# Narrow attention in a four-layer transformer chain: probabilities divided before their transpose, two heads per 32 rows of context

## The diff under test

In the 20 narrow attentions VectorE sums each unit of exponentials and inverts the sums, GpSimd multiplies the probabilities by them, and only then are they transposed, as the wide attention did before. ScalarE evicts all transposes. V now puts a head's 16 columns into one half of its 32, zeros into the other, and the products of an even and an odd head accumulate in the same 32 rows, so that the context is 128x256, already divided and in the layout that E3 reads. E1 has two transposes and exists only in attentions 0 and 1, where VectorE now adds the residual in the same instruction; E2 is gone. The constants load in two parts, the identity first, and the loads of x move ahead of w_q. `PLACES` is rewritten for all engines (not shown), with the new steps in it.

```diff
-def turned_by(u):
-    return "ACT" if wide(u // UNITS) or u % 2 else "DVE"
...
-        O, OnT, Y, xc = ring(2, "O", [P, D]), ring(1, "OnT", [P, D]), ring(2, "Y", [P, D]), ring(2, "xc", [P, D])
+        OnT, Y, xc = ring(2, "OnT", [P, D]), ring(2, "Y", [P, D]), ring(2, "xc", [P, D])
...
+        def own_columns(v):
+
+
+            return v[:, :, :].rearrange("p (i s) (q d) -> p i (s q) d", s=2, d=DK)[:, :, 0::3, :]
+
+        def pairs(ap):
+            return ap.rearrange("p (i s d) -> p i s d", s=2, d=DK)
...
-            sp.dma_start(C[:, :], consts[:, :]).then_inc(consts_in, 16)
+            sp.dma_start(C[:, 0:P], consts[:, 0:P]).then_inc(ident_in, 16)
             load_x(0)
             load_weight("k0")
+            sp.dma_start(C[:, P:C_COLS], consts[:, P:C_COLS]).then_inc(consts_in, 16)
+            for b in range(1, LANES):
+                load_x(b)
             load_weight("q0")
-            load_x(1)
             load_weight("v0")
-            for b in range(2, LANES):
-                load_x(b)
...
-                    for b in range(4):
-                        for t in range(4):
-                            h = 4 * b + t
-                            u = UNITS * n + h % HU // 2
-                            p, at = Pr[P_HOME[("turned", u)]], heads_of(u).index(h) * P
-                            last = pe.matmul(tile_of(it)[32 * t:32 * t + 32, b * P:(b + 1) * P],
-                                             on_ring(V16, "value", n)[:, h, :], p[:, at:at + P], start=True,
-                                             stop=True, skip_group_check=True)
+                    for c in range(KC):
+                        for parity_of in range(2):
+                            for t in range(4):
+                                h = HU * c + 2 * t + parity_of
+                                u = UNITS * n + t
+                                p, at = Pr[P_HOME[("turned", u)]], heads_of(u).index(h) * P
+                                last = pe.matmul(tile_of(it)[32 * t:32 * t + 32, c * P:(c + 1) * P],
+                                                 on_ring(V16, "value", n)[:, h, :], p[:, at:at + P],
+                                                 start=(parity_of == 0), stop=(parity_of == 1), skip_group_check=True)
                     last.then_inc(tile_full, 1)
                 elif kind == "TP":
                     u = it[1]
-                    if wide(u // UNITS):
-                        pe.wait_ge(wide_norm, done("scale", u))
-                    else:
-                        pe.wait_ge(probs, done("exp", u))
+                    pe.wait_ge(p_scaled, done("scale", u))
                     turn(tile_of(it), Pr[P_HOME[("exp", u)]], UH).then_inc(tile_full, 1)
...
-                    turn(tile_of(it), on_ring(OT, "context", ("PV", n)), 4).then_inc(tile_full, 1)
-                elif kind == "E2":
-
-                    n = it[1]
-                    evicted(("E1", n))
-                    turn(tile_of(it), on_ring(O, "e1", n), KC).then_inc(tile_full, 1)
+                    turn(tile_of(it), on_ring(OnT, "narrow_pv", n), KC).then_inc(tile_full, 1)
                 elif kind == "E3":
                     n = it[1]
...
                         parts = [part for h in range(2)
                                  for part in split(on_ring(OT, "context", ("PVW", 2 * n + h)), 4)]
                     else:
-                        evicted(("E2", n))
-                        parts = split(on_ring(OnT, "e2", n), KC)
+                        evicted(("PV", n))
+                        parts = split(on_ring(OnT, "narrow_pv", n), KC)
...
-                    act.activation(v[:, :, 0:DK], tile_of(it)[:, 0:D].rearrange("p (h d) -> p h d", d=DK),
-                                   ACT.Copy).then_inc(tile_act, 1)
+                    act.activation(own_columns(v), pairs(tile_of(it)[:, 0:D]), ACT.Copy).then_inc(tile_act, 1)
...
-                elif kind in ("PV", "PVW"):
+                elif kind == "PVW":
                     i, o = AT["context"][it], on_ring(OT, "context", it)
                     if i >= len(OT):
-                        before = INDEX["context"][i - len(OT)]
-                        reader = ("E1", before[1]) if before[0] == "PV" else ("E3", before[1] // 2)
-                        act.wait_ge(tile_full, done("tile", reader))
+                        act.wait_ge(tile_full, done("tile", ("E3", INDEX["context"][i - len(OT)][1] // 2)))
                     act.activation(o[:, :], tile_of(it)[:, :], ACT.Copy).then_inc(tile_act, 1)
-                elif kind == "E2":
-
-                    n = it[1]
-                    i = AT["e2"][n]
+                elif kind == "PV":
+
+                    n = it[1]
+                    i = AT["narrow_pv"][n]
                     if i >= len(OnT):
-                        act.wait_ge(tile_full, done("tile", ("E3", INDEX["e2"][i - len(OnT)])))
-                    act.activation(on_ring(OnT, "e2", n)[:, :], tile_of(it)[:, 0:D], ACT.Copy).then_inc(tile_act, 1)
+                        before = INDEX["narrow_pv"][i - len(OnT)]
+                        reader = "E1" if att(before) in NO_OUT_WEIGHT else "E3"
+                        act.wait_ge(tile_full, done("tile", (reader, before)))
+                    act.activation(on_ring(OnT, "narrow_pv", n)[:, :], tile_of(it)[:, 0:D],
+                                   ACT.Copy).then_inc(tile_act, 1)
...
-            for i in range(len(V16)):
-                dve.memset(V16[i][:, :, DK:DK + 1], 1.0)
-                last = dve.memset(V16[i][:, :, DK + 1:32], 0.0)
+            for v in V16:
+                last = dve.memset(v[:, :, :], 0.0)
...
-                elif kind == "TP":
-
-                    u = it[1]
-                    p, freed_by = Pr[P_HOME[("turned", u)]], P_FREED_BY[("turned", u)]
-                    if freed_by is not None:
-                        dve.wait_ge(tile_full, done("tile", freed_by))
-                    dve.tensor_copy(p[:, :], tile_of(it)[:, :]).then_inc(tile_dve, 1)
...
                 elif kind == "sums":
                     u = it[1]
-                    i = AT["wide"][u]
+                    i = AT["sums"][u]
                     dve.wait_ge(probs, done("exp", u))
-                    dve.tensor_reduce(on_ring(wsum, "wide", u)[:, :],
+                    dve.tensor_reduce(on_ring(psum, "sums", u)[:, :],
                                       Pr[P_HOME[("exp", u)]][:, :].rearrange("p (h t) -> p h t", t=P), AX_X,
-                                      ALU.add).then_inc(wide_sum, 1)
-                    dve.wait_ge(wide_sum, done("wide", u))
-                    if i >= len(wrec):
-                        dve.wait_ge(wide_norm, done("scale", INDEX["wide"][i - len(wrec)]))
-                    dve.reciprocal(on_ring(wrec, "wide", u)[:, :], on_ring(wsum, "wide", u)[:, :]).then_inc(wide_rec, 1)
+                                      ALU.add).then_inc(p_summed, 1)
+                    dve.wait_ge(p_summed, done("sums", u))
+                    if i >= len(prec):
+                        dve.wait_ge(p_scaled, done("scale", INDEX["sums"][i - len(prec)]))
+                    dve.reciprocal(on_ring(prec, "sums", u)[:, :], on_ring(psum, "sums", u)[:, :]).then_inc(p_inverted, 1)
                 elif kind == "E1":
                     n = it[1]
-                    a, b, i = att(n), batch(n), AT["e1"][n]
-                    t = tile_of(it)[:, :].rearrange("p (h d) -> p h d", d=32)
-                    r = on_ring(rec, "e1", n)
-                    dve.reciprocal(r[:, :].unsqueeze(2), t[:, :, DK:DK + 1]).then_inc(recip_done, 1)
-                    dve.wait_ge(recip_done, done("e1", n))
-                    if i >= len(O):
-                        before = INDEX["e1"][i - len(O)]
-                        if att(before) in NO_OUT_WEIGHT:
-                            dve.wait_ge(summed, done("residual", before))
-                        else:
-                            dve.wait_ge(tile_full, done("tile", ("E2", before)))
-                    o = on_ring(O, "e1", n)[:, :].rearrange("p (h d) -> p h d", d=DK)
-                    r = r[:, :].unsqueeze(2).to_broadcast([P, HEADS, DK])
-                    if a in NO_OUT_WEIGHT:
-                        dve.wait_ge(seen1_done if a else seen0_done, done("batch", b))
-                        last = dve.scalar_tensor_tensor(out=o, in0=t[:, :, 0:DK],
-                                                        scalar=(seen0, seen1)[a][lane(b)][:, 0:1], in1=r, op0=ALU.mult,
-                                                        op1=ALU.mult)
-                    else:
-                        last = dve.tensor_tensor(o, t[:, :, 0:DK], r, ALU.mult)
-                    last.then_inc(tile_dve, 1)
+                    a, b = att(n), batch(n)
+                    dve.wait_ge(seen1_done if a else seen0_done, done("batch", b))
+                    if AT["norm"][("att", n)] >= len(Y):
+                        once(centred, AT["norm"][("att", n)] - len(Y) + 1)
```

(92 more changed lines are left out.)

## The program it belongs to

```python
def attention(x, kv, Wq, Wk, Wv, mask):           # 16 heads, fp32
    scores = einsum('bhqd,bhkd->bhqk', q, k) / sqrt(dk)   # q = x Wq, k = kv Wk, v = kv Wv (+ biases in L1 to L3)
    scores = where(mask, scores, -inf)            # L0: length and causal; L1: given masks; L2, L3: none
    return einsum('bhqk,bhkd->bqhd', softmax(scores), v).reshape(B, S, H * dk)

# L0:  x = LN(x + att0(x, x) * seen0); x = LN(x + att1(x, ctx) * seen1); x = LN(x + ff(x))
# L1:  x = LN(x + att2(x, x) @ Wo);    x = LN(x + att3(x, ctx) @ Wo);    x = LN(x + ff(x))
# L2:  x = LN(x + att4(x, ctx) @ Wo)   (heads of 64)
# L3:  x = LN(x + att5(x, ctx) @ Wo)
```

## Where the time went without the edit

| What | Value |
|---|---|
| time, median of 3 runs (range) | 325.48 us (325.38 to 326.11) |
| profiled execution, its own time / span of its slowest core | 326.89 us / 325.0 us |
| spans of the 8 cores, granted clock | 321.4 to 325.0 us, 0.994 to 0.999 of full speed |
| TensorE matmuls (PE) busy | 309.3 us, 95% of the span |
| VectorE (DVE) busy | 206.3 us, 63% |
| ScalarE (ACT) busy | 209.1 us, 64% |
| GpSimd (POOL) busy | 100.7 us, 31% |
| VectorE on narrow outputs (lines 1190, 1202, 1206) | 5.1 + 3.9 + 5.1 us |
| TensorE's waits for loads at the start | 4.2 us for x, 2.7 us for w_k, 1.2 us for w_q |

### Profiler output for the unedited kernel

How to read it: one execution, slowest core, us unless ns; L and a number is a source line. 1 busy time by engine, 2 the same in 40 slices (tenths; PEclk the granted TensorE clock), 3 DMA queues, 4 the chain that set the end, 5 groups by cost and what they waited for, 6 DMA issues and landing times.

```text
span 325.0 us, 8437 instructions; the slowest of 8 cores (321.4 to 325.0 us)
## 1 busy us (share of the span) xinstructions
PE 309.3 (95%) x3108; PEld 261.9 (81%) x3108; DVE 206.3 (63%) x468; ACT 209.1 (64%) x667; POOL 100.7 (31%) x159
## 2 busy tenths in 40 slices
PE   1899999999999999999999999999999999999992
PEld 1787888888786898889788899998799888788871
DVE  3264998787867767856688345372435728357776
ACT  2256677867674897658778823683178737189970
POOL 1110335433736423224035125062205505131022
PEclk9999999999999999999999999999999999999998
DMA  6999991000000004000030000000000000000001
GB/s 131 303 327 298 314 311 53 2 8 31 0 2 2 1 3 131 0 2 1 2 132 2 3 0 2 0 2 0 4 1 2 2 0 2 2 1 3 2 2 65
DMA packets 11240, 17.47 MB, mean 54 GB/s; under 512 B 832, under 2 KB 9792, under 8 KB 11072
## 3 DMA queue, kind: packets, MB, share of 16 engines
q1 hardware_dynamic: 11200, 16.94, 16.7%
HBM read 16.41 MB, written 0.52 MB: 52 GB/s over the span
## 4 chain that ended last, share of the span: by engine, by line
PE 87%; DVE 4%; ACT 3%; DMA 3%; issue 1%; POOL 0%; SPq 0%; POOLq 0%; DVEq 0%; ACTq 0%
PE bank L614 49%; PE bank L619 18%; PE bank L756 6%; PE bank L782 6%; ACT Pr L951 3%; DMA W<-w_q 3%; PE bank L731 3%; PE bank L806 2%; DVE nmax L1170 2%; PE bank L751 2%; PE bank L769 1%; DVE Pr L1128 0%; POOL rstd L1341 0%; DVE stats L1240 0%; POOLq L399 0%
## 5 line engine op out<-in xcount | busy, mean ns | idle before, releaser
L951 ACT ACTIVATE Pr<-bank,nmax 128x128 f32<-128x128 f32 x384 | 106.8, 414 | 26.6 <-DVE nmax L1170 26.2
L1170 DVE TENSOR_REDUCE nmax<-bank 128x4 f32<-128x512 f32 x96 | 61.1, 683 | 29.7 <-PE bank L731 11.2
L614 PE MATMUL bank<-XT,W 128*128 128x128 f32 x512 | 66.6, 282 | 3.9 <-DMA W<-w_k 2.7
L614 PEld LDWEIGHTS bank<-XT,W 128*128 128x128 f32 x512 | 63.0, 196 | 8.2 <-issue 6.1
L619 PE MATMUL bank<-C,Pr 128*128 128x128 f32 x384 | 53.7, 275 | 1.1 <-ACT Pr L951 0.8
L619 PEld LDWEIGHTS bank<-C,Pr 128*128 128x128 f32 x384 | 43.3, 141 | 6.7 <-ACT Pr L951 2.6
L960 ACT ACTIVATE Pr<-bank 128x512 f32<-128x512 f32 x56 | 34.6, 653 | 12.6 <-PE bank L619 12.6
L1341 POOL TENSOR_SCALAR rstd<-mv 128x1 f32<-128x1 f32 x32 | 15.5, 485 | 64.8 <-DVE mv L1245 64.8
L1128 DVE COPY Pr<-bank 128x512 f32<-128x512 f32 x40 | 27.3, 687 | 10.3 <-PE bank L619 10.0
L1364 POOL TENSOR_TENSOR X<-X,RV 128x256 f32<-128x256 f32 x20 | 14.5, 728 | 47.9 <-PE bank L619 47.9
L1371 POOL TENSOR_TENSOR Pr<-Pr,wrec 128x512 f32<-128x512 f32 x16 | 16.3, 1039 | 33.2 <-DVE wrec L1183 33.1
(11 more groups left out here) (117 smaller groups left out, 471.0 us busy)
## 6 DMA issues: line engine op xcount, KB each, us to landing
RV<-row_vec SPq DMA_DIRECT2D x1, 2304.0 KB, 15.7
W<-w_k SPq DMA_DIRECT2D x5, 256.0 KB, 9.4
W<-w_q SPq DMA_DIRECT2D x5, 256.0 KB, 9.8
W<-w_v SPq DMA_DIRECT2D x5, 256.0 KB, 9.1
W<-w_f SPq DMA_DIRECT2D x1, 1024.0 KB, 8.7
W<-w_g SPq DMA_DIRECT2D x1, 1024.0 KB, 14.0
W<-w_k SPq DMA_DIRECT2D x1, 1024.0 KB, 16.1
W<-w_v SPq DMA_DIRECT2D x1, 1024.0 KB, 16.1
```

Of the source, the lines that this page charges most:

```text
L614: last = pe.matmul(dst, a, b, start=(k == 0), stop=(k == len(lhsTs) - 1))
L951: last = act.activation(p[:, i * P:(i + 1) * P], scores_of(u)[:, i * P:(i + 1) * P], ACT.Exp, bias=nm[:, i:i + 1])
L1170: dve.tensor_reduce(on_ring(nmax, "max", u)[:, :], scores_of(u)[:, :].rearrange("p (h t) -> p h t", t=P), AX_X, ALU.max, negate=True).then ...
```

## On the chip

New time over old: 1.0272, so slower.

The changed kernel takes 334.96 us against 325.8 us on the same chip, a ratio of 1.0272 (1.0242 to 1.0301): slower, outside the predicted range of 312.5 to 322.5 us. In this document a time is the median of all runs of a kernel, while a ratio is taken from its fast runs alone, as some runs come out slower, with a lower granted clock on some of the cores.

What follows compares the result with a forecast made beforehand. TensorE, busy 309.3 of 325.0 us, was taken as the bound: 325.5 - 11.0 = 314.5 us floor, plus 3 us for VectorE's early stretch, less 0.5 us for the earlier first transpose, gave 317 us, range 312.5 to 322.5.

Steps and rivals of the forecast that it cites:

- TensorE's work, 11.0 us off: On TensorE: half of 80 context transposes (6.2 us) and all 24 of normalised output (4.8 us) leave the path.
- four batches in flight should cover: In the middle of the kernel: other batches hide the 1.9 us added to each chain from exponential to transpose.
- VectorE's early surplus, 3 us: From 40 to 80 us: 7 us added to VectorE's 33.5 makes it set the pace, costing 3 us.
- The earlier start, 0.5 us saved: At the start: an earlier first transpose takes 0.5 us off.
- The tail "pays it back": At the end: missing transposes and evictions make up for the 1.9 us longer chain.
- The rival: Ten early attentions: late scaled probabilities expose 1.45 us each, floor grows 14.5 to 329 us; slower overall given 0.10.

## Looking back

### Why the prediction was wrong

The main cause of the measured outcome is the new instruction order, taken together with ScalarE's evictions that it is laid out for. The longer chain of dividing ahead of the transposes needs another order (in the old one the whole change takes 1.29 of the time before), and the prediction charged nothing for it. With nothing divided, the removed TensorE work brings the time down by 7.3 us (ratio 0.9775) in the old order; the same work in the new order, with ScalarE evicting all transposes and the new loads, takes 1.013, so that 11.6 us are lost again (9 to 14 by the intervals). The dividing itself then costs 4.6 us more (1.013 to 1.0272).

- *TensorE's work, 11.0 us off.* By the starts of its matmuls 11.7 us went. That the two agree is luck: the prediction removed 64 transposes where 88 are gone, and priced each by its share of busy time, 0.155 us for the turned context where from start to start it held 0.119 (9.5 / 80). With both counts right its own prices would have given 14.7 us. With the old instruction order, the old sharing of evictions and nothing divided, the kernel took 319.6 us: 7.3 us of the saving become time there. That step held in direction and was too large as time by about a third. TensorE's busy time tells more or less according to the order: it fell by 8.0 us with the savings alone in the old order and by 3.4 us in the changed kernel, with the same matmuls. The Trainium skill says in "Perfetto Trace Analysis", in the section on the Tensor Engine instruction, that the end of a matmul in a profile is modelled and not measured; no run here measures an end, but the rows go with caution about it: a transpose of the removed group lasts 277 ns in the profile, while the next matmul starts after 119.
- *The step that failed: "four batches in flight should cover" the 1.9 us of longer chain.* TensorE takes its instructions in a fixed order, so the other batches cover the chain only if their matmuls stand between a unit's exponentials and its transposes. In the old order they did not: the transposes began 0.6 us after the exponentials ended, and the whole change in that order took 423.8 us (1.29), TensorE waiting 66.2 us for GpSimd's multiplied probabilities. The new order puts other work in between: 3.7 us now pass between exponentials and transposes, and 3.6 us also with nothing divided. The prediction charged the change nothing for its new order, which with its evictions and loads costs the 11.6 us above. How they divide is not settled. With VectorE evicting half of the transposes the new order costs 3.8%, about 12 us (0.9775 to 1.0145); with ScalarE evicting all of them it costs 1.0%, about 3 us (1.0032 to 1.013), as the old order itself loses 2.6% by ScalarE's evictions and the new one nothing. Each comparison has in it one kernel whose evictions stand at places laid out for the other engine. The changed loads, 1.0042 when tried alone, can hold about 1 us. The loss sits at the two ends: against the savings alone in the old order, the new order with nothing divided starts its 500th matmul 9.8 us later (67.5 against 57.7 us), its 2900th 5.3 us later and its last 11.2 us later. That the spacing itself, and not some other trait of the new order, makes these losses was not tried apart.
- *VectorE's early surplus, 3 us.* The place and about the size were right, the mechanism only in part. Without any sums, reciprocals and multiplications the ratio was 1.013 against 1.027 with them: 4.6 us for all the dividing, though the interval of the first (1.0055 to 1.0206) leaves 2 to 7 us. In the traces these two kernels are level at the 200th matmul (35.6 and 35.7 us), 3.8 us apart at the 500th (67.5 and 71.3) and 4.8 at the last, so that most of the loss falls in the early stretch, where VectorE is busy 35.9 and TensorE 34.5 of the 40 us from 20 to 60. But the 68 us of sums and reciprocals do not make it by themselves: with only GpSimd's multiplications left out the ratio was 1.0137, as without any dividing. Putting the multiplications back costs 4.4 us. They lengthen each chain by 1.05 us, and they lengthen instructions of VectorE, whose busy time is 231.9 us without and 237.7 us with them; how the two share the 4.4 us stays open. That VectorE is short with the dividing in place shows when 27 us of evictions are given back to it: 346.0 us. A part of the loss can be the clock: the page of the change shows a granted clock of 0.7 of full speed in the slice near 60 us, at the end of a stretch from 50 to 60 us in which TensorE was busy 7.49 of 10 us. As a mean of the cores it is at half of full speed for 7.3 us before the last matmul, 4.3 us with nothing divided, and not at all in the old order with the savings alone. By an estimate from these times, half of the difference at the most, 1.5 of the 4.6 us, is lost to the clock by dividing, and 2 of the 11.6 us by the new order. The Trainium skill says in "TensorE: Matmul & The Clock Gate", Part 1, that the gate goes between 1.2 and 2.4 GHz with how busy TensorE has been; the rows agree, a granted 0.5 after the stretch with 7.49 of 10 us.
- *The earlier start, 0.5 us saved.* It did not come: the new load order alone made the old kernel 0.4% slower, and the first matmul starts at 4.4 us in the change, at 4.0 before (means of the cores).
- *The tail "pays it back".* It did not, but not because of the dividing. From its 2900th to its last matmul TensorE takes 14.4 us in the change, 14.5 in the new order with nothing divided, and 8.6 with the savings alone in the old order. VectorE's normalisations of the last attention stood at 309 to 321 us before and at 320 to 328 us now.
- *The rival* named waits for scaled probabilities in ten early attentions and 329 us. Its direction was right, its mechanism not: such waits are 3.7 us, since the order had already moved the transposes out of their way, and the larger price is in the move.

In microseconds, worked out from the ratios: -7.3 of savings, +11.6 of order, evictions and loads, +4.6 of dividing, together +8.9. The three are steps from one ratio to the next, so their sum is the measured 1.0272 by the way they are taken and confirms nothing further.

### What to carry to other kernels

With a static order per engine, work inserted between a producer and TensorE can cost more than its duration: the consumers must be moved back behind other batches' work, and here the order that did so lost time at the start and at the end, where few batches are under way. Price a change by two kernels, the savings in the old order and the same work in the new order, before building the rest: here they gave 0.978 and 1.013. When two things change together, as order and evictions did, change each from both sides: the order alone was worth 3.8% or 1.0%, according to which engine evicted. When the freed engine is the full one, count its work from starts of instructions; its busy time was 301.3 us in one order and 306.0 in the other with the same matmuls.

### What the runs showed of the hardware that was not expected

GpSimd's multiplications lengthen single instructions of VectorE that run beside them. These are the spreading of keys and the centring on VectorE before,

```profile
L1057 DVE TENSOR_SCALAR K<-K,parity x8: 341/347/353, 11.4 to 37.8; 128x256 f32<-128x256 f32 x8
L1250 DVE SCALAR_TENSOR_TENSOR xc<-Y,mv,RV x32: 483/485/835, 35.4 to 320.9; 128x256 f32<-128x256 f32 x32
```

and in the changed kernel (shortest, median and longest in ns):

```profile
L1060 DVE TENSOR_SCALAR K<-K,parity x8: 340/353/1131, 10.0 to 39.8; 128x256 f32<-128x256 f32 x8
L1228 DVE SCALAR_TENSOR_TENSOR xc<-Y,mv,RV x32: 483/485/1285, 43.4 to 328.4; 128x256 f32<-128x256 f32 x32
```

The medians stay, the longest grow by 778 and 450 ns, less than one multiplication of 1050 ns. In the mean over their counts this is 8 x 0.23 + 32 x 0.06 = 3.7 us of VectorE's time (means 346 and 533 ns before, 580 and 590 now). The sums, with 96 instructions of 674 ns, don't show it. With only the multiplications of the narrow attentions left out, the spreading takes 347 to 353 ns and the centring 518 ns in the mean. The longest centring there, 993 ns, runs beside another GpSimd instruction, the addition of a bias row to X. The Trainium skill says in "GPSIMD Engine Reference", section Specifications, that VectorE contends with GpSimd for SBUF in instructions of a 2-port mode or with two SBUF inputs; centring reads two tensors and is lengthened, the sums read one and are not, and the rows agree in that. The spreading reads one tensor and is lengthened too; whether it runs in a 2-port mode no run here shows.
